# Unread transposes in TensorE's waits between the front of a token tower and its experts

**Profile.** The page is one execution under the profiler, slowest core; times in us unless marked ns, Lnnn a source line. Parts: engine busy times, 40 slices in busy tenths (PEclk is TensorE's granted clock), DMA queues, the critical chain, the costliest instruction groups (busy, mean ns, idle before and its releaser), DMA issues.

```text
span 883.5 us, 15042 instructions
## 1 busy us (share of the span) xinstructions
PE 808.8 (92%) x4837; PEld 699.2 (79%) x4837; DVE 722.6 (82%) x1634; ACT 610.9 (69%) x1240; POOL 340.3 (39%) x460
## 2 busy tenths in 40 slices
PE   6999999999999998503699999999999999999996
PEld 5878888888888886402499889988998889889996
DVE  5589999999999999878898888989889889446441
ACT  2589989989998998330766747758577585674772
POOL 5234666555556655510203323133042430433421
PEclk9999999999999999855798989999899899998999
DMA  8311222222222211100404104042041230411110
GB/s 190 119 36 33 58 64 59 64 63 58 56 57 56 57 41 50 48 24 4 147 1 150 43 23 153 26 131 68 8 156 37 87 112 1 156 43 37 50 42 24
DMA packets 33807, 58.11 MB, mean 66 GB/s; under 512 B 5614, under 2 KB 25538, under 8 KB 33730
## 3 DMA queue, kind: packets, MB, share of 16 engines
q0 software_dynamic: 9216, 28.06, 11.7%
q1 hardware_dynamic: 23554, 28.47, 10.1%
q10 hardware_dynamic: 960, 0.63, 0.2%
HBM read 40.23 MB, written 16.91 MB: 65 GB/s over the span
## 4 chain that ended last, share of the span: by engine, by line
PE 50%; DVE 4%; issue 2%; DMA 1%; POOL 1%; ACT 1%; POOLq 0%; ACTq 0%; DVEq 0%
PE bank L1579 21%; PE bank L1596 20%; PE bank L1546 5%; PE bank L1412 1%; DMA hrow<-h_rows,lists 1%; PE bank L1594 1%; DVE above L1103 1%; DVE cnt L1107 1%; PE bank L1471 1%; PE bank L1530 0%; DVE cand L1099 0%; POOL out_rows L498 0%; PE bank L1456 0%; DVE flag L1126 0%; DVE thr L1132 0%
## 5 line engine op out<-in xcount | busy, mean ns | idle before, releaser
L491 POOL DMA_INDIRECT hrow<-h_rows,lists x64 | 67.0, 1047 | 250.1 <-DVE lists L1207 230.6
L734 ACT ACTIVATE hf<-bank,b1s 128x512 f32<-128x512 f32 x128 | 87.5, 684 | 88.2 <-PE bank L1579 52.2
L1596 PE MATMUL bank<-w2hi,hhi 128*128 128x256 f32 x512 | 148.4, 290 | 0.0
L1596 PE MATMUL bank<-w2lo,hhi 128*128 128x256 f32 x512 | 144.6, 282 | 0.0
L1596 PE MATMUL bank<-w2hi,hlo 128*128 128x256 f32 x512 | 144.5, 282 | 0.0
L1244 DVE TENSOR_TENSOR hlo<-hf,hhi 128x512 fp32r<-128x512 f32 x128 | 87.4, 686 | 44.0 <-ACT hhi L741 43.4
L498 POOL DMA_INDIRECT out_rows<-xhat,lists x64 | 66.0, 1031 | 118.4 <-DVE xhat L1252 101.6
L1406 PE MATMUL bank<-proj,eT 128*128 128x265 f32 (+1 forms) x384 | 99.3, 395 | 1.4 <-DVE r L971 1.4
L1596 PEld LDWEIGHTS bank<-w2hi,hhi 128*128 128x128 f32 x512 | 97.5, 191 | 1.7
L1596 PEld LDWEIGHTS bank<-w2lo,hhi 128*128 128x128 f32 x512 | 97.7, 191 | 1.3
L1596 PEld LDWEIGHTS bank<-w2hi,hlo 128*128 128x128 f32 x512 | 97.4, 190 | 0.0
(11 more groups left out here) (209 smaller groups left out, 1984.6 us busy)
## 6 DMA issues: line engine op xcount, KB each, us to landing
h_rows<-hrow SPq DMA_DIRECT2D x16, 520.0 KB, 3.4
w1s<-in_w SPq DMA_DIRECT2D x8, 1024.0 KB, 5.7
w2s<-in_w SPq DMA_DIRECT2D x8, 1024.0 KB, 9.3
erow<-in_table,row_of POOLq DMA_INDIRECT x64, 3.7
b2s<-in_b SPq DMA_DIRECT2D x8, 128.0 KB, 3.5
hrow<-h_rows,lists POOLq DMA_INDIRECT x64, 2.8
out_rows<-xhat,lists POOLq DMA_INDIRECT x64, 2.5
work<-in_proj ACTq DMA_DIRECT2D x1, 340.0 KB, 4.0
```

The lines of the kernel that those rows point to most:

```text
L491: pl.indirect_dma_start(grow[:, kb, s, :], None, h1_rows, which).then_inc(g_rows[kb][s], 16)
L734: ac.activation(hf[:, f % 2, :], banks[f % 2][:, :], ACT.Gelu_apprx_tanh, bias=b1s[:, e % 2, f:f + 1]).then_inc(S.gelu_done, 1)
L1596: x = mm(banks[2 + s][:, 0:D], h[:, f, a], w[:, f, :], start=False, stop=(f == FC - 1 and n == 2))
```

**Old kernel.**

- median of 3 runs: 885.95 us (885.25 to 886.09)
- profiled execution, its own time: 885.21 us
- span of the profile: 883.5 us
- TensorE busy: 808.8 us, 92% of the span, 4837 instructions
- VectorE busy: 722.6 us, 82%
- ScalarE busy: 610.9 us, 69%
- mean granted TensorE clock: 0.94

**Computes.**

```
def balanced_assignment(scores):
    T, E = scores.shape
    C = T // E
    taken = jnp.zeros((T,), dtype=bool)
    parts = []
    for e in range(E):
        s = jnp.where(taken, -jnp.inf, scores[:, e])
        _, idx = jax.lax.top_k(s, C)
        parts.append(idx)
        taken = taken.at[idx].set(True)
    return jnp.concatenate(parts)
...
norm = layer_norm(feat, ln_g, ln_b)
sort_by_expert = balanced_assignment(norm @ centroids.T)
routed = feat[sort_by_expert].reshape(E, C, D)
h = layer_norm(routed, ln_g, ln_b)
h = jax.nn.gelu(jnp.einsum('ecd,edf->ecf', h, w1) + b1[:, None, :])
h = jnp.einsum('ecf,efd->ecd', h, w2) + b2[:, None, :]
out = routed + h
```

**Modification.** A helper `turn_ones(n, bank)` lets TensorE transpose a constant matrix of ones n times into the last 128 columns of a PSUM bank, with no semaphore behind it. It is called ahead of waits: 64 times before the last tile's transposes, 24 and 14 times before the counting rounds of expert 0 (and a wait for the front's earlier rows is added before the 24), 4 before its ranks, 44 before its list, 20 before each of the first three rounds of expert 1, 4 before each of the four groups of row transposes, and 8 before the first up-projection. All results stay unread.

```
+            def turn_ones(n, bank=4):
+
+                for _ in range(n):
+                    pe.transpose(banks[bank][:, 3 * P:4 * P], ones[:, :], ident[:, :])
+
             def retrieved_T(m, pair):
+                if (m, pair) == (NM - 1, 0):
+                    turn_ones(64, 0)
                 pe.wait_ge(S.retrieved, m + 1)
...
                 if q == E - 1:
                     return
+                if (q, v) == (0, 0):
+                    pe.wait_ge(S.h1_ready, SUBS * (NM - 1))
+                if q == 0:
+                    turn_ones(14 if v else 24, 4 if v else 5)
+                elif q == 1 and v < 3:
+                    turn_ones(20)
                 pe.wait_ge(S.cnt_ready, STEPS * q + v + 1)
...
             def rank_round(q):
+                if q == 0:
+                    turn_ones(4)
                 wait_after(pe, S.listf_ready, q)
...
             def list_piece(q, i):
+                if (q, i) == (0, 0):
+                    turn_ones(44)
                 if i == 0:
...
                     for s in range(SUBS):
+                        turn_ones(4)
                         pe.wait_ge(S.nb_ready, s + 1)
...
                 n = FC * k + f
 
+                if n == 0:
+                    turn_ones(8)
                 wait_after(pe, S.gelu_done, n - 1)
```

**After the run.** The kernel needs nearly the same time, 0.35% more.

| | before | after |
|---|---|---|
| median | 885.73 us (884.74 to 886.09, 7 runs) | 888.31 us (887.66 to 889.18, 7 runs) |
| ratio after / before | | 1.0035, 95% interval 1.0025 to 1.0045 |
| span of the profile | 883.5 us | 886.5 us |
| mean granted TensorE clock | 0.94 | 0.967 |

What follows compares the result with a forecast made beforehand. Between front and experts, a chain in which TensorE mostly waits and its clock falls to 0.50 was taken as the bound. Gains 2.0 + 0.6 + 1.4 less 2.0 loss gave 2 us: 883.5 us, range 879.5 to 892.

Steps and rivals of the forecast that it cites:

- turns that do not hold the clock: Strongest way to a slower kernel: 14 turns take 3.4 us in waits of 2.23, giving 908 us.
- comes 3 us later, most of which the row gathers hide: First counting round of expert 1, behind 20 turns in a 0.36 us gap: 3 us late, mostly hidden by row gathers.
- Clock held by the turns: Waits between front and experts: unread turns, at about 60% busy, hold TensorE's full clock.
- The rival: Turns do not hold the clock: ten rounds lose 12 us, fillings of 44 and 20 another 10; time 908 us.
- Front, a gain of 2.0 us forecast: End of the front: eight turns save 1.0 us, the last sixteen 265-column products 1.0 to 1.2.
- Counts and ranks, a gain of 0.6 us forecast: Search for expert 0: eleven counts and the rank product together save about 0.6 us at full clock.
- First up-projection, a gain of 1.4 us forecast: First up-projection of the experts: falls from 2.83 to about 1.4 us if the clock holds.
- Small fillings, 2.7 us on the path forecast: Sixteen turns between row turns (1.8 us) and eight before the first up-projection (0.9 us): loss 2.7 us, partly hidden.
- 4.0 us of gains: All forecast gains: 2.0 us front, 0.6 counts and ranks, 1.4 first up-projection.
- a net 0.6 (2.0 less the 1.4 of the up-projection): Behind the list: loss of 2.0 us, hidden part taken off, against a 1.4 us gain in the first up-projection.

**Why the prediction was wrong.**

Forecast were 883.5 us, faster by a sum of 2 us and a little for the counts, in a range of 879.5 to 892; measured were 888.31 against 885.73 us, 2.6 us slower (ratio 1.0035, interval 1.0025 to 1.0045). The time lies in the range, the direction is wrong. The strongest reason named for a slower kernel, turns that do not hold the clock, is not what made it slower.

**The main cause: one filling of 20 turns in a gap of 0.36 us.** A filling is a group of unread transposes, called turns. This one stands ahead of the first counting round of expert 1, whose data are ready when the 64 narrow list products of expert 0 end. During those products the clock falls to 0.50, so that the 20 turns run mostly at half clock and take 4.0 us. The round comes 3.7 us behind the list products instead of 0.36. With all fillings behind the list taken out the kernel took 885.43 us; with this one alone put back, 888.11 us. With the two other fillings of 20 put back instead, it took 885.15 us.

**The failed step: the round "comes 3 us later, most of which the row gathers hide".** The delay was sized well (3.4 us in the trace with that filling alone, counted from the end of the list products); of the hiding only 0.9 us was there. The gathers for expert 0 do run beside it, and without the filling they are on the chain that ended last. But they leave little room: the first up-projection stands in TensorE's order behind the fifth round of expert 1, these rounds are a chain of VectorE steps, and in the kernel before VectorE waits only 0.60 us for the gathered rows. With the filling alone put back, VectorE waited 3.5 us for the first sum and did 2.9 us less work in the five microseconds behind the list, its own steps became the chain that ended last, and the first up-projection started 2.5 us later, counted the same way. The room beside the gathers was never read from the trace.

**Clock held by the turns: right.** It was forecast that unread turns at about 60% busy keep the full clock. In the counting rounds 14 turns take 1.73 us of a round of 2.41, TensorE stands idle for 0.65 us, and the granted clock is 1.00. That is about 73% busy; no run had 60%, so that much of the forecast stays untested. The rival, in which they do not and the time is 908 us, did not come. There was a slip: behind the 24 turns the engine still waited 3.06 us, the clock fell to half in the first round, and 14 turns took 2.96 us there.

**Front, a gain of 2.0 us forecast: mechanism right, worth 0.7 us at the first count.** The eight turns of real data went from 1.97 to 1.09 us and the last sixteen products from 4.96 to 3.75. So the products end 2.2 us earlier. Their rows then wait for a scale that GpSimd delivers at 371.90 us against 372.07, and these 0.17 us the profile was ahead before any filling. The first count comes 0.85 us earlier, 0.68 without that lead. With the fillings up to the list alone the kernel took 885.43 against 885.59 us before, so not even that is shown in the time (interval of the ratio 0.9989 to 1.0006).

**Counts and ranks, a gain of 0.6 us forecast: nothing.** A count takes 0.18 us at full clock and 0.19 at half, and a round 2.41 us instead of 2.42; the slip of the clock took 0.18 us back. From the first count to the start of the list it is 32.38 us after (409.69 - 377.31) and 32.35 before (410.51 - 378.16).

**First up-projection, a gain of 1.4 us forecast: 0.3.** In the chain of waits it takes 2.51 us instead of 2.83:

```profile
432.32 2.51 PE bank L1599 x6
```

Between the row turns and the fifth round of expert 1 TensorE waits 3.30 us with no filling, and the clock falls to half just after the products start (mean 0.57 from 432 to 434 us). The eight turns ahead of them did not prevent it.

**Small fillings, 2.7 us on the path forecast: less.** Taking the 24 turns (four of 4 between the row turns, 8 ahead of the first up-projection) out of the full change gave 0.5 us (888.31 to 887.84), which is not clear of the noise. Where the fillings of 20 are out already, the 24 turns cost 1.2 us (886.62 against 885.43). Then they lie in the chain of waits, at 0.70 to 0.95 us for four against 0.44 at full clock; beside late rounds part of their time is room that those leave.

So of 4.0 us of gains 0.65 us reached the list, and behind it 3.4 us were lost where a net 0.6 (2.0 less the 1.4 of the up-projection) was put down. What isn't settled is a scatter of 1.7 us behind the passage: from the third up-projection to the end, the profiles of eight kernels with the same work there range from 448.4 to 450.1 us, with the falls of the clock at different places. What a fall costs there was not measured. The main cause does not hang on it: it rests on medians of eleven runs, and in the profiles the third up-projection starts 26.77 us after the list products with that filling and 23.86 without.

**What to carry to other kernels.**

A filling that keeps the clock up pays only where the work behind it both depends on the clock and lies on the path: the counting sums gained nothing, and the gain of the wide products ended at the next engine's result. Size each filling by the clock that is granted at its place, and put none where the data are ready; here one such filling made the whole loss. Where a delay seems hidden behind a transfer, look for the engine that it leaves idle (here VectorE) and read how long that engine waits for the transfer now: 0.60 us was most of the room that a delay of 3 us found.

**What the runs showed of the hardware.**

The clock can fall under an engine that is busy without a break. In the changed kernel TensorE is 5.00 of 5.00 us busy from 410 to 415 us with products of 16 columns, and the mean clock of the stretch is 0.68, falling from 1.00 to 0.50. A wait of 1.47 us stands ahead of these products, so it isn't shown that they alone make it fall; that they do not raise it is shown by the kernel before, where it stays at 0.50 through all 64. Their time does not depend on it: the 64 take 5.78 us in the kernel before, all at half clock, and 5.79 us after, over a third of them at full.

Transposes alone held the clock and raised it: 64 of them ran for 7.15 us with 1.00 granted throughout, where in the kernel before, with TensorE idle, it was down to 0.50 by 366 us. Behind the list, where nothing but the 20 turns ran from 415.33 us, it rose from 0.50 (415 to 418 us) to 1.00 (from 420 us on); in the kernel without fillings behind the list it stayed at 0.50 from 412 to 432 us. The Trainium skill, in "TensorE: Matmul & The Clock Gate", Part 4: PE-mode transpose, says that the full clock does not engage for transpose-mode. For these float32 turns the trace does not agree, and the measurement decides. The trace lists them as MATMUL and does not show whether that mode was on.
